# Perceiver layer on eight cores: the first half of the key weights is issued from ScalarE's DMA queue instead of SyncE's

## The chip, the cores and the metric

The kernel runs on all 8 cores of one Trainium2 chip. Its time is the device time of the slowest core in microseconds (us), as a median over runs. Cores 0 to 3 lie on one die, cores 4 to 7 on the other. Beside plain runs there is one profiled execution, from which all spans and rows are taken. A core's span goes from its first to its last instruction.

## The reference

The program computes three residual layers on a batch of 2 with 128 tokens of 512 channels, and a context of 2048 tokens of 512 channels:

```python
x = x + xattn(layernorm(x), ctx, ctx, Wq, bq, Wk, bk, Wv, bv, Wo, bo)   # 16 heads of 32
x = x + attn(layernorm(x), W_Q, W_K, W_V)      # per token, over the 16 heads
x = x + ffn(layernorm(x), W_r, W_k, W_v, mu_r, mu_k)   # mixes each token with the one before
```

Here `xattn` is softmax attention, `softmax((x@Wq+bq) (ctx@Wk+bk)^T / sqrt(32)) (ctx@Wv+bv)`, followed by the output projection. The change touches only the start of this first layer.

## The kernel before

**Tiling.** A core has one of the two batch elements and 33 tokens of it. Its context is laid out twice in SBUF: transposed (`ct_raw`, 16 tiles of 128 context tokens, used for the logits) and in rows (`cr_raw`, for the weighted sums). Both are split into a high and a low part, `ct_hi` by ScalarE (line 700) and `ct_lo` by VectorE (line 931), so that three matmuls in the short float format give nearly full precision (lines 406, 410 and 414).

**The key projection is absorbed into the queries.** The context is never multiplied by the key weights. The queries of a head are laid out in blocks (`q_blk`, line 1012) and are multiplied by the transposed key weights `wkt_sb` (`absorbed(h)`, lines 373 to 385). The result is read out of PSUM as `qp_hi` (ScalarE, line 709) and `qp_lo` (VectorE, line 925), and then the logits of tile after tile are `ct` times `qp`. All of this goes by two halves of the heads: half 0 needs blocks 0 and 1 of the query weights (`wq_sb`, 256 KB each) and `wkt_sb` half 0 (512 KB); half 1 needs blocks 2 and 3 and the other half of `wkt_sb`, and is done while the logits of half 0 run.

**The order at the start.** There is no planner; each engine's program is written out by hand, and semaphores tie them together.

- SyncE issues every load, in this order: `x_cols` (78 KB, line 268), query weights 0 and 1 (line 270), key weights 0 (line 273), context tiles 0, 1 and 2-3 (256, 256 and 512 KB, line 277), query weights 2 and 3, context tiles 4-7 (1024 KB), key weights 1, context tiles 8-11 and 12-15, the constants, and the row context in four parts of 1024 KB.
- TensorE: `warm_up` matmuls on a constant, the means of `x`, more warm-up, the first matmul of `queries(0)` (line 534; it waits for query weights 0), the variances, the rest of `queries(0)`, `queries(1)` (waits for query weights 1), two more warm-up matmuls, `absorbed(0)` (waits for key weights 0 and for `q_set` at 2), `key_bias(0)` (line 392), and then the logits.
- VectorE: the layer norm, and for blocks 0 and 1 of the queries `q_raw` (line 1010) and `q_blk` (line 1012), which sets `q_set`; then `ct_lo` of tile 0, and `qp_lo` in two parts.
- ScalarE waits for `eps_set`, loads the table for Sqrt with one small activation (line 689), waits for the variances and takes their root (line 695), loads the table for Exp, and then does `ct_hi` of tile 0, `qp_hi` in two parts (banks 4-5, then 6-7), and from there `ct_hi` of the next tiles between the read-outs of the logits (`sc`, line 715).

The waits that matter at the start are these:

```python
def absorbed(h):
    pe.wait_ge(in_wkt[h], 16)
    ...
    pe.wait_ge(S["q_set"], (h + 1) * MPH)
def queries(m, ins=range(KT)):
    pe.wait_ge(in_wq[m], 16)
# ScalarE, right before absorbed_high(0, 0):
context_t_high(0)
```

Of the kernel before, what the change touches and what calls it, by code (L numbers as in the profile page):

```python
# [39 lines left out]
MPH = KT // HALVES  # L40
# [29 lines left out]
def perceiver(nc, x, consts, bv, wq, wkt, ctx_t, ctx_r, wv, wo, w_q, w_k, w_v, f_k, f_r, f_v, out):  # L70
    with ExitStack() as ctx:
        def sem(name):
            return ctx.enter_context(nc.semaphore(name))
# [4 lines left out]
        def place(name, shape, dt=F32):  # L78
            n = 2 if dt is BF16 else 4
            for k in shape[1:]:  # L80
                n *= k
            t = nc.alloc_sbuf_tensor_at(name, shape, dt, offset=at[0])
            at[0] += (n + 31) // 32 * 32
            return t
# [56 lines left out]
        wkt_sb = place("wkt_sb", [P, KT, D])  # L141
# [93 lines left out]
        in_wkt = [sem(f"in_wkt{h}") for h in range(HALVES)]  # L235
# [30 lines left out]
        @block.sync  # L266
        def _(sp):
            sp.dma_start(x_cols[:, :], x).then_inc(S["in_x"], 16)
            def query_weights(m):
                sp.dma_start(wq_sb[:, m, :, :], wq[m]).then_inc(in_wq[m], 16)  # L270

            def key_weights(h):
                sp.dma_start(wkt_sb[:, h * MPH:(h + 1) * MPH, :], wkt[h]).then_inc(in_wkt[h], 16)

            def context_t(i):
                a, b = CT_LOADS[i]
                sp.dma_start(ct_raw[:, a:b, :, :], ctx_t[i]).then_inc(in_ct[i], 16)

            query_weights(0)
            query_weights(1)  # L280
            key_weights(0)
            for i in range(3):
                context_t(i)
            query_weights(2)
            query_weights(3)
            context_t(3)
            key_weights(1)
            for i in range(4, len(CT_LOADS)):
                context_t(i)
            sp.dma_start(const[:, :, :], consts).then_inc(S["in_const"], 16)  # L290
            for i, (a, b) in enumerate(CR_LOADS):
                sp.dma_start(cr_raw[:, a:b, :], ctx_r[i]).then_inc(in_cr[i], 16)

            sp.wait_ge(S["qk_mm"], HALVES * NKT)
            for n in TAIL_WEIGHTS:
                sp.dma_start(w_sb[n][:, :, :], dram[n]).then_inc(in_w[n], 16)
                if n == "w_k":
                    sp.dma_start(bv_rows[:, :], bv).then_inc(S["in_bv"], 16)

            for i, n in enumerate(LAST_WEIGHTS):  # L300
                sp.wait_ge(S["pv_mm"], PAIRS + 2 * (i + 1))
                sp.dma_start(w_sb[n][:, :, :], dram[n]).then_inc(in_w[n], 16)
            for h in range(2):
                o = slice(h * KT // 2, (h + 1) * KT // 2)
                sp.wait_ge(S["fin_set"], h + 1)
                sp.dma_start(out[:, o, :], fin[:, o, :]).then_inc(S["stored"], 16)
            sp.wait_ge(S["stored"], 2 * 16)
# [374 lines left out]
        def _(act):  # L682
            warmed = [0]

            def load_table(func):

                if warmed[0]:
                    act.wait_ge(S["act_chain"], warmed[0])
                act.activation(warm[:, :], eps[:, :], func).then_inc(S["act_chain"], 1)
                warmed[0] += 1  # L690

            def deviation(n):
                act.wait_ge(S["var_set"], n + 1)
                d = (std0, std, std)[n]
                act.activation(d[:, 2, :], d[:, 1, :], ACT.Sqrt, bias=eps[:, :]).then_inc(S["std_set"], 1)
# [46 lines left out]

            act.wait_ge(S["eps_set"], 1)
            load_table(ACT.Sqrt)
            deviation(0)
            load_table(ACT.Exp)
            context_t_high(0)
# [671 lines left out]
```

## Time and profile before

| | us |
|---|---|
| median of 3 runs | 150.25 |
| lowest and highest of them | 150.06, 150.59 |
| the profiled execution, its own time | 150.97 |
| its span on the slowest core (core 4) | 149.2 |
| spans of all eight cores | 147.5 to 149.2 |

| engine of core 4 | busy, share of the span |
|---|---|
| TensorE matmul | 141.1 us, 95% |
| TensorE weight load | 137.4 us, 92% |
| VectorE | 116.5 us, 78% |
| ScalarE | 85.9 us, 58% |
| GpSimd | 15.7 us, 10% |

How to read it: the time lies 1.77 us above the span of the slowest core, which is what the execution needs around its first and last instruction. All loads go through one DMA queue (q1) over 16 DMA engines, 19.74 MB in all. Its share of them, 41.8% over the span, says little, as nearly half of the bytes move in the first 40 us, at 300 to 360 GB/s from the fourth of 40 slices on.

### The profile page before, as it was taken

To read this page: it belongs to the slowest core of one execution; us is meant where nothing else is said; L and a number is where in the kernel's file an instruction comes from. 1 tells how busy PE (TensorE), PEld (TensorE's weight loads), DVE (VectorE), ACT (ScalarE), POOL (GpSimd) and SP (SyncE) were. 2 spreads that over 40 slices of the span, in tenths; PEclk is the share of its full clock that TensorE was granted. 3 is DMA by queue.
4 is the path that set the end of the run, shared out by engine and by line. 5 is a ranking of instruction groups with operands and counts; after the bars stand their busy time and mean duration, and the time that the engine had idled before them with its cause. 6 is when DMAs were issued, how large, how long until landed. Compare 5 with 4: busy or idle time off the path is not lost.

```text
span 149.2 us, 3103 instructions; the slowest of 8 cores (147.5 to 149.2 us)
## 1 busy us (share of the span) xinstructions
PE 141.1 (95%) x1274; PEld 137.4 (92%) x1275; DVE 116.5 (78%) x216; ACT 85.9 (58%) x146; POOL 15.7 (10%) x35
## 2 busy tenths in 40 slices
PE   7959999999999999999999999999999979899892
PEld 7849999999999999999999999999999879876891
DVE  0437284989599999798499999999979749777873
ACT  3139345967597478731676684517481448865710
POOL 4200000000000000050000011099100100200000
PEclk9999999999999999999999999999999999999999
DMA  4989999999200000009999800160607000000000
GB/s 91 204 252 359 306 334 323 334 345 327 92 2 4 0 0 0 4 0 275 248 310 283 362 2 4 18 264 0 281 4 277 4 2 4 0 4 0 0 4 18
DMA packets 4189, 19.93 MB, mean 134 GB/s; under 512 B 720, under 2 KB 848, under 8 KB 2256
## 3 DMA queue, kind: packets, MB, share of 16 engines
q1 hardware_dynamic: 4176, 19.74, 41.8%
q8 instruction: 10, 0.16, 0.5%
q14 instruction: 3, 0.02, 0.1%
HBM read 19.68 MB, written 0.07 MB: 132 GB/s over the span
## 4 chain that ended last, share of the span: by engine, by line
PE 85%; DMA 6%; DVE 3%; ACT 2%; issue 2%; SPq 1%; DVEq 0%
PE ps L406 11%; PE ps L410 10%; PE ps L414 10%; PE ps L444 10%; PE ps L450 10%; PE ps L445 10%; DMA wkt_sb<-in_wkt 6%; PE ps L334 4%; PE ps L346 3%; PE ps L382 3%; PE ps L488 3%; PE ps L525 2%; PE ps L358 1%; PE ps L534 1%; PE ps L653 1%
## 5 line engine op out<-in xcount | busy, mean ns | idle before, releaser
L444 PE MATMUL ps<-p_hi,cr_hi 128*128 128x264 f32 x120 | 30.9, 289 | 0.0
L445 PE MATMUL ps<-p_hi,cr_lo 128*128 128x264 f32 x120 | 30.4, 284 | 0.0
L445 PEld LDWEIGHTS ps<-p_hi,cr_lo 128*128 128x128 f32 x120 | 22.7, 189 | 0.0
L444 PEld LDWEIGHTS ps<-p_hi,cr_hi 128*128 128x128 f32 x120 | 22.6, 189 | 0.0
L406 PE MATMUL ps<-qp_hi,ct_hi 128*128 128x264 f32 x128 | 21.7, 290 | 0.0
L410 PE MATMUL ps<-qp_hi,ct_lo 128*128 128x264 f32 x128 | 20.8, 284 | 0.0
L414 PE MATMUL ps<-qp_lo,ct_hi 128*128 128x264 f32 x128 | 20.8, 284 | 0.0
L715 ACT ACTIVATE sc<-ps 128x264 f32<-128x264 f32 x32 | 12.4, 389 | 13.0 <-PE ps L414 12.0
L450 PE MATMUL ps<-p_lo,cr_hi 128*128 128x264 f32 x120 | 19.5, 285 | 0.0
L406 PEld LDWEIGHTS ps<-qp_hi,ct_hi 128*128 128x128 f32 x128 | 17.8, 188 | 0.3 <-ACT qp_hi L709 0.2
L410 PEld LDWEIGHTS ps<-qp_hi,ct_lo 128*128 128x128 f32 x128 | 17.7, 188 | 0.0
L414 PEld LDWEIGHTS ps<-qp_lo,ct_hi 128*128 128x128 f32 x128 | 17.7, 188 | 0.0
L450 PEld LDWEIGHTS ps<-p_lo,cr_hi 128*128 128x128 f32 x120 | 16.6, 189 | 0.0
L931 DVE TENSOR_TENSOR ct_lo<-ct_raw,ct_hi 128x1024 fp32r<-128x1024 f32 (+1 forms) x9 | 9.9, 1104 | 6.4 <-ACT ct_hi L700 6.4
L728 ACT ACTIVATE p_hi<-sc 128x528 fp32r<-128x528 f32 x16 | 10.2, 640 | 8.0 <-PE ps L450 7.8
L970 DVE TENSOR_TENSOR p_lo<-sc,p_hi 128x528 fp32r<-128x528 f32 x16 | 11.3, 705 | 0.3
L721 ACT ACTIVATE sc<-sc 128x528 f32<-128x528 f32 x16 | 10.1, 640 | 2.2 <-DVE sc L966 2.1
L966 DVE TENSOR_TENSOR sc<-sc,shift 128x528 f32<-128x528 f32 x16 | 10.9, 704 | 0.2
L700 ACT ACTIVATE ct_hi<-ct_raw 128x1024 fp32r<-128x1024 f32 (+1 forms) x9 | 8.5, 961 | 3.7 <-DMA ct_raw<-in_ctx_t 3.7
L947 DVE TENSOR_TENSOR top<-top,sc 128x528 f32<-128x528 f32 x12 | 8.5, 712 | 2.6 <-ACT sc L715 2.4
L937 DVE TENSOR_TENSOR cr_lo<-cr_raw,cr_hi 128x1024 fp32r<-128x1024 f32 x8 | 9.8, 1222 | 0.8 <-ACT cr_hi L704 0.6
L979 DVE TENSOR_TENSOR acc<-acc,sc 128x528 f32<-128x528 f32 x12 | 8.4, 702 | 0.1
(213 smaller groups left out, 241.7 us busy)
## 6 DMA issues: line engine op xcount, KB each, us to landing
cr_raw<-in_ctx_r SPq DMA_DIRECT2D x4, 1024.0 KB, 26.1
ct_raw<-in_ctx_t SPq DMA_DIRECT2D x3, 1024.0 KB, 16.3
wq_sb<-in_wq SPq DMA_DIRECT2D x4, 256.0 KB, 7.4
wkt_sb<-in_wkt SPq DMA_DIRECT2D x2, 512.0 KB, 10.6
w_q_sb<-in_w_q SPq DMA_DIRECT2D x1, 1024.0 KB, 7.1
w_k_sb<-in_w_k SPq DMA_DIRECT2D x1, 1024.0 KB, 11.2
wv_sb<-in_wv SPq DMA_DIRECT2D x1, 1024.0 KB, 14.0
wo_sb<-in_wo SPq DMA_DIRECT2D x1, 1024.0 KB, 16.2
```

The costliest lines, as they stand in the source:

```text
L406: pe.matmul(o, ct_hi[:, t, kt, :], qp_hi[:, kt, c], start=kt == 0, stop=False)
L410: pe.matmul(o, ct_lo[:, t, kt, :], qp_hi[:, kt, c], start=False, stop=False)
L414: last = pe.matmul(o, ct_hi[:, t, kt, :], qp_lo[:, kt, c], start=False, stop=kt == KT - 1)
L444: pe.matmul(o, cr_hi[:, t, d], hi, start=t == 0, stop=False)
L445: pe.matmul(o, cr_lo[:, t, d], hi, start=False, stop=False)
L450: last = pe.matmul(o, cr_hi[:, t, d], lo, start=False, stop=t == NKT - 1)
L715: act.activation(sc[:, h, t, :], ps[:, n % 2, 0:HC], ACT.Copy).then_inc(S["s_set"], 1)
L721: act.activation(src, src, ACT.Exp, scale=SCALE).then_inc(S["p_set"], 1)
L728: act.activation(p_hi[:, g % SLOTS, :, :], sc[:, h, 2 * pair:2 * pair + 2, :], ACT.Copy).then_inc(S["p_hi_set"], 1)
L931: dve.tensor_tensor(ct_lo[:, o, :, :], ct_raw[:, o, :, :], ct_hi[:, o, :, :].bitcast(F32), ALU.subtract).then_inc(S["ct_lo_set"], 1)
L966: dve.tensor_tensor(o, o, tiles_over(shift[:, h, :], 2), ALU.add).then_inc(S["sub_set"], 1)
L970: dve.tensor_tensor(p_lo[:, h, 2 * pair:2 * pair + 2, :], sc[:, h, 2 * pair:2 * pair + 2, :], p_hi[:, (h * PAIRS + pair) % SLOTS, :, :].bi ...
```

## The change

The issue of key weights 0 is taken out of SyncE's sequence, where it stood between query weights 1 and context tile 0. ScalarE issues the same transfer on its own DMA queue, after the first table load and before it waits for the variances. The semaphore, the bytes and the places in memory are the same. Key weights 1 stay with SyncE.

```diff
@@ sync
             query_weights(0)
             query_weights(1)
-            key_weights(0)
             for i in range(3):
                 context_t(i)
@@ scalar
             act.wait_ge(S["eps_set"], 1)
             load_table(ACT.Sqrt)
+            act.dma_start(wkt_sb[:, 0:MPH, :], wkt[0]).then_inc(in_wkt[0], 16)
             deviation(0)
             load_table(ACT.Exp)
```

## Rows read from the trace of the kernel before

**Rows 1.** The page's chain that ended last: shares by engine, then by line.

```profile
PE 85%; DMA 6%; DVE 3%; ACT 2%; issue 2%; SPq 1%; DVEq 0%
```

**Rows 2.** The chain of core 4 in order: start us, us, what.

```profile
2.11 8.30 DMA wkt_sb<-in_wkt
...
10.45 2.07 PE ps L382 x16
12.52 0.45 PE ps L392 x4
```

**Rows 3.** Spans of cores: us, mean granted clock.

```profile
core 0: 147.5 us, clock 0.999
core 1: 148.6 us, clock 1.000
core 2: 148.9 us, clock 0.998
...
core 4: 149.2 us, clock 0.999
core 5: 148.1 us, clock 0.997
```

**Rows 4.** Timeline of core 4: start us, us, what [idle before <-releaser].

```profile
1.16 0.90 SPq L270 DMA_DIRECT2D wq_sb<-in_wq  x2
...
2.03 0.20 ACT L689 ACTIVATE warm<-eps 128x1 f32<-128x1 f32 x1
2.11 0.43 SPq L273 DMA_DIRECT2D wkt_sb<-in_wkt  x1
2.58 1.69 SPq L277 DMA_DIRECT2D ct_raw<-in_ctx_t  x3
...
6.77 0.32 ACT L695 ACTIVATE std<-std,eps 128x33 f32<-128x33 f32 x1 [4.54 <-DVE std L917]
...
7.05 0.97 PEld L534 LDWEIGHTS ps<-cen,wq_sb 128*128 128x128 f32 x8 [0.17 <-DMA wq_sb<-in_wq]
...
8.45 0.35 DVE L1012 SCALAR_TENSOR_TENSOR q_blk<-q_raw,x_cols,head_of 128x132 f32<-128x132 f32 x1
...
11.07 0.63 ACT L700 ACTIVATE ct_hi<-ct_raw 128x512 fp32r<-128x512 f32 x1 [2.46 <-DMA ct_raw<-in_ctx_t]
11.72 0.61 ACT L709 ACTIVATE qp_hi<-ps 128x528 fp32r<-128x528 f32 x1
...
12.70 0.30 PEld L406 LDWEIGHTS ps<-qp_hi,ct_hi 128*128 128x128 f32 x2
```

**Rows 5.** Timeline of core 0: VectorE's last query block, key weights used, logits begin.

```profile
8.41 0.36 DVE L1012 SCALAR_TENSOR_TENSOR q_blk<-q_raw,x_cols,head_of 128x132 f32<-128x132 f32 x1
8.88 1.87 PEld L382 LDWEIGHTS ps<-q_blk,wkt_sb 128*128 128x128 f32 x16 [0.50 <-DMA wkt_sb<-in_wkt]
...
11.13 0.30 PEld L406 LDWEIGHTS ps<-qp_hi,ct_hi 128*128 128x128 f32 x2
```

**Rows 6.** Timeline of core 5, the same stretch.

```profile
7.03 0.97 PEld L534 LDWEIGHTS ps<-cen,wq_sb 128*128 128x128 f32 x8 [0.69 <-DMA wq_sb<-in_wq]
...
9.23 1.87 PEld L382 LDWEIGHTS ps<-q_blk,wkt_sb 128*128 128x128 f32 x16 [0.78 <-DMA wkt_sb<-in_wkt]
```

**Rows 7.** Timeline of core 2, the same stretch.

```profile
10.21 1.87 PEld L382 LDWEIGHTS ps<-q_blk,wkt_sb 128*128 128x128 f32 x16 [1.84 <-DMA wkt_sb<-in_wkt]
```

**Rows 8.** The page's DMA queues: packets, MB, share of 16 engines.

```profile
q1 hardware_dynamic: 4176, 19.74, 41.8%
```

**Rows 9.** Windows of core 4: stretch, busy by engine, PEclk, DMA share, GB/s.

```profile
0.00:4.00 4.00, 3.01 (x14) 3.01 (x15) 0.33 (x6) 1.49 (x2) 1.82 (x9) 1.00 0.64 90
4.00:5.00 1.00, 1.00 (x6) 1.00 (x6) 0.49 (x2) 0.00 (x0) 0.71 (x5) 1.00 0.12 45
5.00:8.00 3.00, 2.91 (x22) 2.49 (x21) 1.50 (x6) 1.21 (x2) 0.00 (x0) 1.00 1.07 272
8.00:12.00 4.00, 2.20 (x19) 2.01 (x19) 0.93 (x4) 1.50 (x4) 0.00 (x0) 1.00 0.86 277
...
9.00:10.00 1.00, 0.00 (x0) 0.00 (x0) 0.00 (x0) 0.00 (x0) 0.00 (x0) 1.00 0.77 178
```

**Rows 10.** Chain of core 1 in order: start us, us, what.

```profile
5.59 12.52 DMA ct_raw<-in_ctx_t
18.13 1.07 ACT ct_hi L700
```

## The prediction

> **What bounds the kernel now.** I read the chain of waits first. TensorE holds 85% of it and DMA 6% [rows 1], and in order of time that DMA is one piece, the one this change moves: key weights 0, issued at 2.11 us and used at 10.45 on core 4 [rows 2]. Behind it comes TensorE work without a gap: 2.07 us of `absorbed(0)`, 0.45 us of `key_bias(0)`, and the logits from 12.70 [rows 2, 4].
>
> The second view is the spans of the cores, since the slowest sets the time. Core 4 starts its logits at 12.70 and has 149.2 us; core 0 starts at 11.13 and has 147.5 [rows 3 to 5]. 149.2 − 12.70 = 136.5 and 147.5 − 11.13 = 136.4: from the first logit on both cores need the same, so a microsecond at the start is a microsecond of the span. Core 1 is an exception that matters as a floor: its chain goes through the context tiles 4 to 7, which land at 18.1 [rows 10], and it ends at 148.6 [rows 3].
>
> The third view is the timeline of the start, to see which of two inputs of `absorbed(0)` is late. The queries: on core 4 query weights 1 are in by 7.05, the last `q_blk` ends at 8.45 + 0.35 = 8.80 [rows 4], and core 0 shows that TensorE follows 0.11 us behind it (8.41 + 0.36 = 8.77, start at 8.88) [rows 5]. So from the landing of query weights 1 to `absorbed(0)` are 8.80 + 0.11 − 7.05 = 1.86 us. The key weights: they are late by 10.45 − 8.91 = 1.54 us on core 4, by 10.21 − 8.88 = some 1.3 us on core 2 [rows 5, 7], by 9.23 − 8.91 = 0.3 us on core 5 [rows 6], and by nothing on core 0. The first two are the two slowest cores [rows 3]. A third input sits just behind: context tile 0 is in by 11.07, and ScalarE splits it (0.63 us) before it reads `qp_hi` at 11.72 [rows 4].
>
> **What the change does, part by part.**
>
> SyncE loses one issue of 0.43 us, and its 0.04 us to the next [rows 4]. All that stands behind it is issued 0.47 us earlier: context tiles 0 to 3, query weights 2 and 3, context 4 to 7 and so on. Worth nothing by itself: tile 0 is issued at 2.58 and is in at 11.07, so it waits 8.5 us in the transfer queue and not for its issue [rows 4].
>
> ScalarE gains one issue. It stands behind the table load and one small activation that ends at 2.23, and before a wait that ends at 6.77 after 4.54 us of idling [rows 4]. The same issue took 0.43 us on SyncE, and even three of them with their waits took 1.69 us [rows 4]. By either it ends before 4.0, well ahead of 6.77, so on ScalarE it costs nothing. It would cost its length only if it came after 6.4, and no row puts it there. The transfer is then handed over at about 2.23 (0.12 us later than now), or as early as ScalarE's sequencer can run ahead of its table load, that is near 0.8.
>
> What is left is the order in which the bytes move, and here lies the whole effect. Today one queue carries everything [rows 8], and by issue order query weights 1 (256 KB) go before key weights 0 (512 KB), which go before context tile 0. Afterwards two queues stand before the same 16 engines. To say who is met by whom, I count bytes. By 4.0 us core 4 has moved 4.0 × 90 = 360 KB, in the next microsecond 45 KB [rows 9]; `x` and query weights 0 are 78 + 256 = 334 KB (342 in thousands of bytes, as the rate counts). So about when a transfer handed over near 2.2 to 2.7 can begin, query weights 1 are almost entirely still to move. They will meet the key weights head on.
>
> The trace of before has no two queues that compete, so I bound it. At the lower end query weights 1 keep their place and land at 7.03 to 7.05 [rows 4, 6]: no cost. At the upper end the two share the engines until both are through, and query weights 1 land when key weights 0 land today, since the sum of their bytes is the same: 10.45 on core 4, 10.21 on core 2, 9.23 on core 5 [rows 4 and 2, 7, 6]. Then `absorbed(0)` starts 1.86 us behind: 12.31, 12.07 and 11.09, later than today by 1.86 us on each. Spans: 151.06, 150.8 and 149.96.
>
> How far towards the upper end? The packet count speaks for a strong effect. The 29 transfers of the program have 128 rows and 16 completions each, 29 × 144 = 4176, which is what q1 shows [rows 8]: a packet is a row of one partition. The rows of the key weights are 4 KB, those of the query weights 2 KB. If engines take a packet from each queue in turn, 8 rows of each per engine end together, which is the upper end. Against the full price on the slowest cores: query weights 1 keep a head start of some 0.5 us in the issue (the second half of the 0.90 us that end at 2.06, against a hand-over near 2.2 [rows 4]), and core 4's late landing comes from a slack stretch (178 GB/s at 9 to 10 us [rows 9]) that may come only after query weights 1 are through. I therefore take half of the price on cores 4 and 2 and the full one on core 5 and its like: 149.2 + 0.93 = 150.1, 148.9 + 0.93 = 149.8, and 149.96. The slowest of them is at 150.1 to 150.3, a span longer by 1.0 us.
>
> The Trainium skill has a rule on exactly this: "DMA: Bandwidth & Descriptors", section "Queues, rings and completion order", says in its paragraph on arbitration that each DMA engine goes round between the queues that have work for it, one whole packet at a time. By it alone the sum would be the upper end, +1.86 us. The same page, under "Issuing engines are not separate DMA queues", holds that issuing from several engines saves only the sequencer's time; by that rule the gain here is the 0.43 us that the rows show to be hidden.
>
> Two things beside it. Context tile 0 is needed at 11.07 in any order, because all transfers up to it are the same bytes; with `absorbed(0)` later than today it stops mattering. And TensorE, which does nothing from 9 to 10 us and begins `absorbed(0)` at 10.45, would stand idle until as late as 12.31; the granted clock stayed at 1.00 in the idle microsecond [rows 9], the 2.4 GHz level, and I put nothing on the longer gap, though a lower clock for the first logits would add to the upper end.
>
> **The sum.** Against the profiled execution (150.97 = span 149.2 + 1.77): 150.1 to 150.3 of span, +1.0 us, makes 151.97. The median of the runs shown lies 0.72 under it, so 150.25 + 1.0 = 151.25.
>
> **The rivals.**
>
> *Nothing moves (A).* The engines work in order of arrival across both queues; the key weights are handed over 0.12 us later than today, nothing that counts. For it: rows already waiting are fetched ahead of later ones. Against it: query weights 1 are not through when the key weights arrive (360 KB at 4.0 us [rows 9]). Within 0.1 us of today: 150.2.
>
> *The key weights fall back (B).* They let query weights 1 through but share with context tile 0, and land with it. `absorbed(0)` then starts at about 11.1 on core 4 instead of 10.45: +0.6 us, 150.9. For it: tile 0 is issued 0.47 us earlier. It has the sign of the forecast.
>
> *The start gets quicker (C), the other side.* Between 4 and 5 us all but nothing moves, 45 KB on core 4 against 272 a microsecond later [rows 9]. If that hole belongs to the one queue, and a second one fills it, 45 KB become 272: the rest comes 0.83 us earlier, key weights and tile 0 both. `absorbed(0)` starts at 9.62, logits at 11.87, span 148.4, with core 1's floor at 148.6 − 0.83 = 147.8 [rows 3]: 149.4. It decides from where the queries stay in front: query weights 1 must land by 9.62 − 1.86 = 7.76. A milder form, in which only the key weights come earlier, ends at once: tile 0 at 11.07 holds `qp_hi` to 11.70, the logits start at 12.35, 0.35 us sooner, 149.9, which counts as no change. Against C: the hole comes with the transfers in flight, whose rate afterwards (272 to 277 GB/s) is that of the engines [rows 9] and not of a queue.
>
> **How the numbers follow.** The forecast, query weights delayed by half to all of the price, 0.45; B 0.12; A, with the milder form of C and a delay below 0.45 us, 0.28; C in full 0.15. Single runs of this kernel spread by 0.5 us, so 0.3% (0.45 us) is about what can be told from no change. Faster by more than 0.3% is C: 0.15. Within 0.3%: 0.28. Slower: forecast and B, 0.57. Range 149.7 to 152.2: above, the full price (150.25 + 1.86 = 152.1); below, A and the milder form of C (149.9), and part of C.
>
> **What would show it.** After the change: query weights 1 used later than 7.05 (the second half of line 534's weight loads), `q_blk` ending with them and not at 8.80, and `absorbed(0)` released by VectorE's `q_blk` and no longer by the DMA. On core 0 its start must go from 8.88 to over 9.9. ScalarE's issue should stand near 2.2 and its square root still near 6.8. A would show the same starts on all cores. C would show over 200 GB/s from 4 to 5 us and `absorbed(0)` before 9.7 on core 4. I am wrong if query weights 1 still land by 7.1.

## The result, and the profile after it

The change makes the kernel slower: 153.68 us against 150.38, which is 3.3 us between the medians of four runs each, and a ratio of 1.0191 with a 95% interval of 1.0149 to 1.0233. Runs more than 1.5% above the fastest of their kernel, or with one die slowed, are left out of every ratio and median here. The sign was forecast; the size was not. +1.0 us was predicted, and 153.68 lies outside the range of 149.7 to 152.2.

The spans of the profiled execution of the changed kernel (us, mean granted TensorE clock), to be set beside [rows 3]:

```profile
core 0: 147.8 us, clock 0.998
core 1: 151.4 us, clock 1.000
core 2: 150.1 us, clock 0.989
core 3: 150.7 us, clock 0.984
core 4: 151.8 us, clock 0.995
core 5: 148.4 us, clock 0.996
core 6: 150.7 us, clock 0.989
core 7: 148.3 us, clock 0.998
```

There are two groups: cores 0, 5 and 7 stand where they stood, and five others are at 150.1 to 151.8. The page's DMA queues show that the change did what it says, as a second queue with one transfer (128 rows and 16 completions, 0.52 MB):

```profile
q1 hardware_dynamic: 4032, 19.22, 38.2%
q10 hardware_dynamic: 144, 0.52, 1.2%
```

The chain of core 4 in order (start us, us, what) no longer goes through the key weights, as in [rows 2], but through query weights 0:

```profile
1.17 6.29 DMA wq_sb<-in_wq
...
8.80 2.93 PE ps L533 x14
...
12.64 2.53 PE ps L381 x16
```

Two things are to be seen. Query weights 0 arrive near 7.5, nearly two microseconds late. And the matmuls behind them are slow: 14 of line 533 (534 of the kernel before) take 2.93 us. (The views count two records for each of these matmuls, 16 for the eight of blocks 0 and 1, and so do the counts below.) The timelines of core 4, and of core 0, where it did not happen, show the same with the waits. Core 4:

```profile
0.74 1.28 ACT L688 ACT_TABLE_LOAD   x1 [0.74 <-PEq L1406]
0.74 0.38 SPq L268 DMA_DIRECT2D x_cols<-in_x  x1
0.91 0.38 ACTq L744 DMA_DIRECT2D wkt_sb<-in_wkt  x1
1.17 0.90 SPq L270 DMA_DIRECT2D wq_sb<-in_wq  x2
4.83 1.04 POOL L1311 TENSOR_TENSOR bk_rep<-x_cols,ones_r 128x512 f32<-128x512 f32 x1 [3.50 <-DMA x_cols<-in_x]
7.57 0.50 PEld L533 LDWEIGHTS ps<-cen,wq_sb 128*128 128x128 f32 x2 [0.97 <-issue]
8.38 3.12 PEld L533 LDWEIGHTS ps<-cen,wq_sb 128*128 128x128 f32 x14
9.17 0.32 ACT L694 ACTIVATE std<-std,eps 128x33 f32<-128x33 f32 x1 [6.94 <-DVE std L917]
12.00 0.36 DVE L1012 SCALAR_TENSOR_TENSOR q_blk<-q_raw,x_cols,head_of 128x132 f32<-128x132 f32 x1
12.51 2.67 PE L381 MATMUL ps<-q_blk,wkt_sb 128*128 128x132 f32 x16
15.35 0.30 PEld L405 LDWEIGHTS ps<-qp_hi,ct_hi 128*128 128x128 f32 x2
```

Core 0:

```profile
6.57 1.64 PEld L533 LDWEIGHTS ps<-cen,wq_sb 128*128 128x128 f32 x14
9.16 1.87 PEld L381 LDWEIGHTS ps<-q_blk,wkt_sb 128*128 128x128 f32 x16 [0.49 <-issue]
```

The first four lines of core 4 are the key to it. ScalarE's issue starts at 0.91, not near 2.2: its sequencer handed the transfer over while the engine was still loading its table (0.74 to 2.02). That is 0.26 us before query weights 0 (1.17) and 0.17 us behind `x` (0.74). From issue to landing the key weights take 5.6 us on core 4 (the last number of the row below, from the view of DMA issues), so they are in at 6.5, ahead of the query weights:

```profile
wkt_sb<-in_wkt ACTq DMA_DIRECT2D x1, 512.0 KB, 5.6
```

The weight loads of line 533 take 3.12 us for 14 on core 4 and 1.64 on core 0, a factor of 1.9. The windows of core 2 (stretch, busy by engine, PEclk, DMA share, GB/s) name the cause, the granted clock:

```profile
6.00:7.00 1.00, 0.00 (x0) 0.02 (x1) 0.00 (x0) 0.00 (x0) 0.00 (x0) 1.00 0.97 295
7.00:8.00 1.00, 0.99 (x7) 1.00 (x8) 0.20 (x1) 0.00 (x0) 0.00 (x0) 0.75 1.07 377
8.00:9.00 1.00, 1.00 (x7) 1.00 (x6) 0.46 (x2) 0.85 (x2) 0.00 (x0) 0.50 0.81 293
```

0.50 is the lower of TensorE's two levels, 1.2 GHz instead of 2.4. On core 4 the same column reads 1.00 throughout, though its matmuls are as slow: there the durations are to be believed.

**Two ways to the lower level.** TensorE starts there in every kernel, the one before too. On core 0 of before the first twelve warm-up records take 2.93 us (0.24 us each), and the six behind the means 0.83 (0.14 each):

```profile
0.99 2.93 PE L314 MATMUL ps<-avg 128*128 128x128 f32 x12 [0.99 <-POOL avg L1306]
4.05 0.83 PE L314 MATMUL ps<-avg 128*128 128x128 f32 x6
```

On core 4 of the change the six still take 1.49:

```profile
5.41 1.49 PE L313 MATMUL ps<-avg 128*128 128x128 f32 x6
```

There, and on core 1, `x` was late and the clock had not risen at all before line 533. (Core 4 of before has 1.48 for the six as well, but the first two records of line 534 at 5.72 take 0.43 us, against 0.71 at 7.60 now: there it had risen.) On cores 2 and 6 the six take 0.83, and the clock fell again behind the wait for query weights 0, in which TensorE stood idle for almost 2 us; on core 3 it rose late and fell within line 533.

**The account of core 4**, from its first logit at 12.70 before [rows 4] to 15.35 now, +2.65 us (the span: 149.2 to 151.8). Query weights 0 are first used at 7.57 instead of 5.69: +1.88. From there to `absorbed(0)` it takes 12.47 − 7.57 = 4.90 us. Before it was 3.22 to where the queries were ready (8.91), and then 1.54 of waiting for the key weights: so +1.68 for slow matmuls and −1.54 for a wait that is gone. `absorbed(0)` to the first logit takes 2.88 instead of 2.25: +0.63. The sum is +2.65. So the early key weights gave back all of their own lateness, and two new costs came in: 1.88 us for the late query weights and 1.68 + 0.63 = 2.31 us for the clock.

### The profile page after: what moved, and what is told of

The parts are those of the page before. It is cut to its first block, busy times and chain, and to the rows that moved or that the text cites. A ratio compares the mean times of both kernels' runs of the same rounds, so it can differ in the third digit from the quotient of the medians.

```text
span 151.8 us, 3104 instructions; the slowest of 8 cores (147.8 to 151.8 us)
## 1 busy us (share of the span) xinstructions
PE 144.1 (95%) x1275; PEld 140.2 (92%) x1275; DVE 116.5 (77%) x216; ACT 85.9 (57%) x146; POOL 15.8 (10%) x35
## 4 chain that ended last, share of the span: by engine, by line
PE 87%; DMA 4%; DVE 3%; ACT 2%; issue 2%; SPq 0%; DVEq 0%
PE ps L405 11%; PE ps L409 10%; PE ps L413 10%; PE ps L449 10%; PE ps L443 10%; PE ps L444 10%; DMA wq_sb<-in_wq 4%; PE ps L333 4%; PE ps L533 4%; PE ps L345 3%; PE ps L381 3%; PE ps L487 3%; PE ps L524 2%; PE ps L357 1%; PE ps L323 1%
## 5 line engine op out<-in xcount | busy, mean ns | idle before, releaser
L714 ACT ACTIVATE sc<-ps 128x264 f32<-128x264 f32 x32 | 12.5, 391 | 14.1 <-PE ps L413 13.0
L449 PEld LDWEIGHTS ps<-p_lo,cr_hi 128*128 128x128 f32 x120 | 16.6, 189 | 0.0
L720 ACT ACTIVATE sc<-sc 128x528 f32<-128x528 f32 x16 | 10.1, 641 | 2.9 <-DVE sc L966 2.9
L970 DVE TENSOR_TENSOR p_lo<-sc,p_hi 128x528 fp32r<-128x528 f32 x16 | 11.3, 705 | 0.3
## 6 DMA issues: line engine op xcount, KB each, us to landing
w_v_sb<-in_w_v SPq DMA_DIRECT2D x1, 1024.0 KB, 17.4
```

The costliest lines, as they stand in the source:

```text
L449: last = pe.matmul(o, cr_hi[:, t, d], lo, start=False, stop=t == NKT - 1)
L714: act.activation(sc[:, h, t, :], ps[:, n % 2, 0:HC], ACT.Copy).then_inc(S["s_set"], 1)
L720: act.activation(src, src, ACT.Exp, scale=SCALE).then_inc(S["p_set"], 1)
L970: dve.tensor_tensor(p_lo[:, h, 2 * pair:2 * pair + 2, :], sc[:, h, 2 * pair:2 * pair + 2, :], p_hi[:, (h * PAIRS + pair) % SLOTS, :, :].bi ...
```

## The experiments

**Theory O** (A in two of the expectations): both queues are served nearly in the order of issue; 512 KB issued at 0.91 stand ahead of the query weights and disturb `x`; TensorE then has gaps, and works at half clock on some cores. **The rivals**: a second queue costs by itself (Q); the two are served in turn, as the prediction had it (T); the half clock is no cost of its own.

The chips differed a little, so every run is told as a ratio to runs of before on its own chip. This table has, for the eight cores of each profiled execution, when a stage began (us):

| kernel | key weights 0 issued | `x` used (GpSimd) | query weights 0 used | last `q_blk` | `absorbed(0)` | time, ratio to before |
|---|---|---|---|---|---|---|
| before | 2.11 | 2.7 to 3.2 | 5.0 to 5.9 | 8.1 to 8.7 | 8.6 to 10.5 | 1 |
| the change | 0.91 | 3.6 to 4.8 | 6.1 to 7.7 | 8.7 to 12.0 | 9.2 to 12.5 | 1.0191 |
| e1_after_table | 2.26 | 2.8 to 3.3 | 5.2 to 5.8 | 8.1 to 8.8 | 9.9 to 10.5 | 1.0094 |
| e8_in_its_place | 2.26 | 2.7 to 3.8 | 5.2 to 5.9 | 7.8 to 8.6 | 8.7 to 10.1 | 1.0031 |
| e6_after_wq0 | 3.9 to 5.6 | 2.7 to 3.7 | 5.2 to 5.7 | 8.1 to 8.9 | 13.4 to 17.4 | 1.0549 |
| e4_sync_first | 1.17, SyncE | 2.8 to 3.8 | 7.2 to 10.4 | 10.1 to 14.9 | 10.6 to 15.3 | 1.0259 |
| e5_half | 0.91, half of it | 3.7 to 4.6 | 5.3 to 7.2 | 8.4 to 11.0 | 8.9 to 11.5 | 1.0052 |
| e7_x_scalar | 1.64, SyncE | 4.7 to 5.5 | 5.9 to 7.1 | 8.6 to 10.8 | 9.1 to 11.3 | 1.0048 |
| e9_cold_before | 2.11 | 2.8 to 3.5 | 4.4 to 5.9 | 8.9 to 10.3 | 9.3 to 10.8 | 1.0104 |

### The issue held until the table is loaded

```diff
+            act.wait_ge(S["act_chain"], 1)
             act.dma_start(wkt_sb[:, 0:MPH, :], wkt[0]).then_inc(in_wkt[0], 16)
```

> The change, with ScalarE's issue held until its first small activation has ended: near 2.25 us instead of 0.91. Theory O (what costs is that 512 KB go ahead of, and among, x and query weights 0, because the sequencer ran ahead of its table load; the half clock is a consequence): x is in by about 3.0 again and query weights 0 by 5.6 to 6.3, no core works at half clock at line 533 for long; time 150.3 to 151.6, with query weights 1 later than before as the blind sum had it (+1.0 us). Theory Q (a second queue over the same engines costs by itself, whenever it is filled): query weights 0 still near 7.4 on the slow cores and the time near 153.5.

Measured: 1.0094 (1.0059 to 1.0129), and 1.0088 (1.0055 to 1.0121) when it was repeated on another chip. This is the change as the prediction had imagined it. The timeline of core 2:

```profile
2.26 0.37 ACTq L745 DMA_DIRECT2D wkt_sb<-in_wkt  x1
8.06 0.36 DVE L1013 SCALAR_TENSOR_TENSOR q_blk<-q_raw,x_cols,head_of 128x132 f32<-128x132 f32 x1
9.93 0.63 ACT L699 ACTIVATE ct_hi<-ct_raw 128x512 fp32r<-128x512 f32 x1 [1.51 <-DMA ct_raw<-in_ctx_t]
10.12 1.87 PEld L381 LDWEIGHTS ps<-q_blk,wkt_sb 128*128 128x128 f32 x16 [2.09 <-DMA wkt_sb<-in_wkt]
```

Here `x` and both query weights are as in the kernel before, so the second queue is no cost by itself: Q falls. But the last `q_blk` ends at 8.42 too. Query weights 1 do not meet the key weights at all, against the expectation, which kept the sum of the prediction. What is late are the key weights, and they land behind context tile 0 (9.93), which SyncE now issues at 2.11, just ahead of ScalarE's 2.26. The price of 0.9% came out near the expected one, but by another way, and a part of it is the clock. On core 4, the slowest, TensorE idles for 2.02 us before the key weights are in, and `absorbed(0)` then takes 2.64 us instead of 2.07:

```profile
10.45 2.64 PE L381 MATMUL ps<-q_blk,wkt_sb 128*128 128x132 f32 x16 [2.02 <-DMA wkt_sb<-in_wkt]
12.00:13.00 1.00, 1.00 (x6) 1.00 (x6) 0.71 (x1) 0.26 (x1) 0.00 (x0) 0.50 1.22 414
```

(The second line is of its windows; 0.50 is the granted clock.) Over the ten runs of this kernel that count, the slowest core has a mean granted clock of 0.987 to 0.989 in seven, at 152.33 to 153.29 us, and of 0.995 or 0.997 in the other three, at 151.84 to 152.14. Late key weights alone so cost some 0.6 to 0.9 us over the 151.23 of before on the chip of those three; the rest comes with the clock.

### The issue held, and put in its old place in time

```diff
             query_weights(1)
+            sp.wait_ge(S["in_x"], 16)
             for i in range(3):
                 context_t(i)
@@ scalar: as in the run above
```

> ScalarE's issue held to 2.25 us once more, beside the next kernel. As measured before: key weights in at 9.9 to 10.5 us on all cores, behind context tile 0, and 0.6 to 1.3% over before.

> The same, and SyncE issues context tile 0 and all that follows only once x is in, near 3.0 us, so that ScalarE's issue at 2.25 stands between query weights 1 and tile 0 in time, as it did in one queue. Theory A (both queues are served nearly in the order of issue): the key weights land as before, at 8.6 to 10.4, some 0.8 us earlier than in the run above, the queries are untouched, and the time is within 0.3% of before. Theory T (the queues are served in turn): the key weights still meet query weights 1 and take half of the engines from them: last q_blk later than 9.3 us on most cores, time 0.5% or more over before.

Measured: 1.0031 (1.0002 to 1.0059). The timeline of core 4:

```profile
2.26 0.37 ACTq L746 DMA_DIRECT2D wkt_sb<-in_wkt  x1
3.32 1.28 SPq L277 DMA_DIRECT2D ct_raw<-in_ctx_t  x3
8.35 0.36 DVE L1014 SCALAR_TENSOR_TENSOR q_blk<-q_raw,x_cols,head_of 128x132 f32<-128x132 f32 x1
8.82 1.87 PEld L382 LDWEIGHTS ps<-q_blk,wkt_sb 128*128 128x128 f32 x16 [0.50 <-DMA wkt_sb<-in_wkt]
```

With query weights 1 issued before it and tile 0 behind it, a transfer on the other queue is in when it was in one queue (`absorbed(0)` starts at 8.7 to 10.1 over the cores), and it leaves the queries alone. That is theory O; service in turn (T) asked for a last `q_blk` beyond 9.3. The 0.3% that is left is not at this place. The chain of core 4 runs through context tiles 4 to 7 instead, the floor that core 1 showed before [rows 10]:

```profile
5.95 11.64 DMA ct_raw<-in_ctx_t
```

They are issued at 5.95 here, through the added wait, and at 5.59 on core 1 of before; but they land at 17.59, no later than the 18.11 there. So what makes the 0.3%, whose interval reaches down to 0.02%, is open.

### The issue held until query weights 0 are in

```diff
+            act.wait_ge(in_wq[0], 16)
             act.dma_start(wkt_sb[:, 0:MPH, :], wkt[0]).then_inc(in_wkt[0], 16)
```

> The change, with ScalarE's issue held until query weights 0 are in, near 5.6 us, when SyncE's queue holds context tiles 0 to 3 and query weights 2 and 3, more than 1.5 MB. Theory T (the engines take from both queues in turn): 512 KB at a half to two thirds of some 300 GB/s are 2.6 to 3.5 us, and with 1 to 2 us from hand-over to first bytes and from last bytes to landing the key weights are in at 9.7 to 11, absorbed(0) starts then, time +0.3 to +1.5 us over before. Theory A (in the order of arrival across queues): they land behind all that SyncE has issued, near 14, and the time is 4 us or more above before.

Measured: 1.0549 (1.0463 to 1.0635). The timeline of core 2:

```profile
5.62 0.37 ACTq L745 DMA_DIRECT2D wkt_sb<-in_wkt  x1
...
16.61 2.70 PEld L381 LDWEIGHTS ps<-q_blk,wkt_sb 128*128 128x128 f32 x12 [7.75 <-DMA wkt_sb<-in_wkt]
```

(The view ends at 19 us and shows 12 of the 16 records.) It took 11 us to land 512 KB that had a queue of their own, because SyncE had handed over context tiles 0 to 7 and query weights 2 and 3 before, 2.6 MB. The lower clock adds to the price here too: `absorbed(0)` takes 3.7 to 3.9 us instead of 2.07. Service in turn gave 9.7 to 11 and is out. The Trainium skill has that rule ("DMA: Bandwidth & Descriptors", section "Queues, rings and completion order"); the measurement differs from it here, and decides. Strict order of issue isn't the whole truth either: on cores 1 and 6, issued at 5.45 and 5.51, the key weights were in at 14.5 and 13.9, earlier than on cores 2, 3 and 7 (issued at 5.62, 5.56 and 5.48, in at 16.6, 16.1 and 17.4). And key weights 1, which SyncE issued 0.08 to 0.30 us ahead of them on these five cores, landed behind them, at 18.5 to 18.7. Why is open.

### One queue, the key weights first

```diff
+            key_weights(0)
             query_weights(0)
             query_weights(1)
-            key_weights(0)
```

> No second queue: SyncE issues key weights 0 right behind x, ahead of the query weights. Theory O (order of bytes): x stays at 3.0, since nothing is ahead of it, query weights 0 land behind 512 KB more, at 7.2 to 7.8, later than or as in the change, and the time is 151.5 to 153.7, depending on whether TensorE's gap lowers the clock. Theory Q (it is the second queue): query weights 0 below 6.5 and the time below 151.

Measured: 1.0259 (1.0206 to 1.0312). No second queue, and it is as slow as the change or slower, with query weights 0 used at 7.2 to 10.4 (7.2 to 7.8 was expected, and at most 153.7 us; it took 155.37). On core 4:

```profile
1.17 0.43 SPq L273 DMA_DIRECT2D wkt_sb<-in_wkt  x1
8.09 0.50 PEld L534 LDWEIGHTS ps<-cen,wq_sb 128*128 128x128 f32 x2 [2.75 <-issue]
8.90 3.12 PEld L534 LDWEIGHTS ps<-cen,wq_sb 128*128 128x128 f32 x14
```

So the order alone makes the query weights late. `x` is nearly as in before here (2.8 to 3.8), with 0.43 us between its issue and the next; in the change, with 0.17 us, it came at 3.6 to 4.8.

### Half of the key weights early

```diff
+            act.dma_start(wkt_sb[:, 0:1, :], wkt[0][:, 0:1, :]).then_inc(in_wkt[0], 16)
@@ tensor, in absorbed(h)
-                pe.wait_ge(in_wkt[h], 16)
+                pe.wait_ge(in_wkt[h], 16 if h else 32)
@@ sync, in the place of key_weights(0)
+            sp.dma_start(wkt_sb[:, 1:2, :], wkt[0][:, 1:2, :]).then_inc(in_wkt[0], 16)
```

> Half of key weights 0 (256 KB) issued by ScalarE at 0.91 us, the other half by SyncE in the old place. Order theory: 256 KB instead of 512 stand ahead of query weights 0, so they land at 6.2 to 7.0 instead of 6.1 to 7.7 (5.0 to 5.8 in before); x again a microsecond late; fewer cores at half clock than in the change: +0.4 to +2 us over before. Rival (the mere presence of an early second transfer does all the harm, whatever its size): as the change, +2.5 to +3.2 us.

Measured: 1.0052 (1.0024 to 1.0080). Half of the bytes ahead cost much less than half: query weights 0 come 0.3 to 1.3 us late instead of 1.1 to 1.8, and cores 0, 3 and 5 (spans 150.2, 149.2, 150.1) worked at half clock in line 534, against five. `x` is as late as in the change, so what delays it is not the size of its neighbour.

### Only x from ScalarE

```diff
-            sp.dma_start(x_cols[:, :], x).then_inc(S["in_x"], 16)
@@ scalar, first of all
+            act.dma_start(x_cols[:, :], x).then_inc(S["in_x"], 16)
```

> The kernel before with only x (78 KB) issued by ScalarE, first thing, and SyncE starting with query weights 0, so that every other transfer is issued 0.42 us earlier. Theory O: x is small, the query weights and key weights move up a little, x stays under 3.5 us: -0.4 to 0 us against before. Rival (whatever shares the engines with x makes it late, as in the change where it came at 3.6 to 4.8 us): x lands beyond 3.9, TensorE gets a gap ahead of the means and loses its clock on some cores: +0.5 to +2.5 us.

Measured: 1.0048 (1.0010 to 1.0086), the rival's side. 78 KB that share their moment with query weights 0 come two microseconds late, as on core 6:

```profile
0.73 0.40 ACTq L742 DMA_DIRECT2D x_cols<-in_x  x1
5.48 1.04 POOL L1311 TENSOR_TENSOR bk_rep<-x_cols,ones_r 128x512 f32<-128x512 f32 x1 [4.15 <-DMA x_cols<-in_x]
```

### The clock by itself

More work for TensorE, with the loads of the change, and the same addition to the kernel before as a control:

```diff
-            warm_up(WARM_UPS)
+            warm_up(WARM_UPS + 2)
...
-            warm_up(WARM_UPS // 2)
+            warm_up(WARM_UPS // 2 + 2)
```

> The change, with two more warm-up matmuls ahead of the means and two more behind them, so that TensorE has no gap before x and almost none before query weights 0. Theory O with the clock as a term of its own: on the cores where line 533 took 2.9 us and line 381 up to 2.5 us they take 1.7 and 2.05 again, which gives back 1.5 to 2 us: 151.5 to 152.3; query weights 0 land as late as in the change, near 7.4. Rival (the half clock is bound to the late landing or to the queue, not to TensorE's gaps, or costs nothing at the end): the time stays within 0.5 us of 153.7, or rises by the 1 to 2 us of the added matmuls.

> The kernel before with the same four extra warm-up matmuls: the control for the run above. If they only restore a clock that the change lost, they give nothing here, as line 534 runs at full rate already: 150.0 to 150.8, with core 4 and 2 still held by the key weights. If they help by some other way (a faster clock in all cores), the time falls below 149.8.

Measured: 1.0023 (0.9997 to 1.0049) with the change's loads, 1.0003 (0.9971 to 1.0036) with those of before, where line 534 starts later (5.7 to 6.9) for the added matmuls and the time stays. As the first of these stood on another chip than the change, both were run again side by side:

> The change itself once more, so that it stands on the same chip and beside the same runs of before as the next one. Every theory: 1.5 to 2.3% slower than before.

> The change with the four extra warm-up matmuls again, now beside the change itself. Theory O with the clock as a term of its own: some 2 us below the change, 0.2 to 0.8% above before. Rival (the difference between the two was the chip and not the matmuls): within 0.5 us of the change.

Measured: 154.13 us for the change (1.0174, 1.0089 to 1.0260) and 152.03 with the four matmuls (1.0037, 0.9994 to 1.0080), so 2.1 us are given back. Core 5 in the change, and then with the added matmuls:

```profile
4.56 1.04 POOL L1311 TENSOR_TENSOR bk_rep<-x_cols,ones_r 128x512 f32<-128x512 f32 x1 [3.23 <-DMA x_cols<-in_x]
8.52 0.71 PE L533 MATMUL ps<-cen,wq_sb 128*128 128x96 f32 x2 [1.89 <-DMA wq_sb<-in_wq]
9.52 2.91 PE L533 MATMUL ps<-cen,wq_sb 128*128 128x96 f32 x14
```

```profile
4.29 1.04 POOL L1311 TENSOR_TENSOR bk_rep<-x_cols,ones_r 128x512 f32<-128x512 f32 x1 [2.96 <-DMA x_cols<-in_x]
8.14 0.43 PE L533 MATMUL ps<-cen,wq_sb 128*128 128x96 f32 x2 [0.94 <-DMA wq_sb<-in_wq]
8.66 1.70 PE L533 MATMUL ps<-cen,wq_sb 128*128 128x96 f32 x14
```

The loads are equally late in both (`x` used at 4.3 to 4.6, query weights 0 at 8.1 to 8.5), and the 14 matmuls take 2.91 and 1.70 us. The four matmuls do not always suffice. In the profiled execution, 154.59 us long, core 7 alone still fell to half clock (span 152.8, all others at most 150.2), and two more of the ten, at 154.86 and 155.38, have a core with a mean granted clock of 0.978. The 152.03 is the median of the other seven; with all executions of both kernels the medians are 154.77 and 152.31, 2.5 us apart.

From the other side, the kernel before with fewer warm-up matmuls and all its loads in place:

```diff
-            warm_up(WARM_UPS)
+            warm_up(WARM_UPS // 3)
...
-            warm_up(WARM_UPS // 2)
```

> The kernel before, all loads as they were, without the three warm-up matmuls behind the means and with two instead of six ahead of them. If TensorE's gaps alone set its clock, line 534's sixteen matmuls take some 2.9 us for 14 instead of 1.7 on most cores and absorbed(0) may run slow too, with x and query weights landing at 3.0 and 5.6 as before: +0.5 to +2.2 us (part of it hides behind the key weights on cores 2 and 4). If the late loads are the whole of the change's cost and the clock none of it: no change in time, within 0.3%.

Measured: 1.0104 (1.0071 to 1.0137). On all eight cores the last `q_blk` stands 1.63 or 1.64 us behind the one before it, not 0.49 as on core 0 of before. On core 0:

```profile
5.90 0.71 PE L534 MATMUL ps<-cen,wq_sb 128*128 128x96 f32 x2 [2.29 <-DMA wq_sb<-in_wq]
6.90 3.14 PE L534 MATMUL ps<-cen,wq_sb 128*128 128x96 f32 x14
```

Less work for TensorE ahead of line 534, with no change in the loads, is enough for the half clock. It had not risen yet, as on cores 1 and 4 of the change. The Trainium skill says, in "TensorE: Matmul & The Clock Gate", section "Part 1: The HAM clock gate", that the lower clock is the default and that activity lifts it. The rows agree: 3.14 us for the 14 records here, 1.70 with all the warm-up matmuls.

None of these kernels beats the one before; the nearest is that with the four added matmuls and the old loads, at no difference.

## Why the prediction was wrong

**Right:** the key weights were the end of the chain on cores 2 and 4, and a microsecond at the first logit is one of the span (151.8 − 15.35 = 136.45 now). The issue costs ScalarE nothing (0.38 us at 0.91). After the change `absorbed(0)` waits for the queries and not for the key weights, and the kernel is slower. That these two came true is in part luck, as the mechanism they were to follow from did not act.

**The hand-over, taken at 2.23 us.** This step failed first, and the size of the result hangs on it. It was read off the end of ScalarE's small activation; the text named "near 0.8" as the other bound, and then priced only the first. The issue came at 0.91, and the transfer stood before both query weights. Held to 2.26, the change costs 0.9%; let go at 0.91, 1.7 to 1.9%.

**Query weights 1 meet the key weights head on, +1.86 us in full.** This mechanism failed. With the hand-over that it assumed, the queries kept their time on all eight cores, and the key weights were late instead, behind tile 0: what the prediction had as rival B, at +0.6 us (150.9). It measures 0.6 to 0.9 us where the clock stays up, and some 1.4 us in the median, with the clock. The argument from 128 rows in each transfer and from engines that take packets in turn fell with it. Rival A had the order of arrival right, but it gave "no change": it had the wrong hand-over, and it left out that tile 0 is now issued ahead of the key weights.

**Query weights 0, taken as safe.** They counted as moved by 4.0 us. They were the late ones, by 1.88 us on core 4, and `x` with them.

**The clock, put at nothing.** The text saw that a longer idle stretch might lower it, and added no number. It is the larger part: 1.68 + 0.63 = 2.31 us on core 4, and 2.1 us of the time between the two kernels that were run side by side. In the change the gaps that mattered were not the one in view (before `absorbed(0)`), but those ahead of the means and of query weights 0, which late loads open. With the issue held to 2.26 it was the one in view. The reading behind the zero, a granted clock of 1.00 in the idle microsecond [rows 9], is also weaker than it looked, as that column can read 1.00 on a core whose matmuls are slow.

**The signs that were named.** "On core 0 over 9.9" was wrong (9.16), as were the issue near 2.2 and the square root near 6.8 (0.91 and 9.17).

## What to carry to other kernels

A transfer moved to another engine's queue keeps no place: it goes in at the moment when that engine's sequencer reaches the instruction, which runs ahead of the work in front of it unless a wait holds it, and in these runs what was issued clearly before it, on either queue, mostly went first. So count the bytes ahead of each critical load by issue time over all queues. Then look what TensorE does while it waits for the first loads, since a gap there can cost more than the late load itself.

## What the runs showed of the hardware that was not expected

- ScalarE's queue issued a DMA at 0.91 us, while its table load (0.74 to 2.02) and an activation stood ahead of it in the program.
- Two hardware queues over the same 16 engines are served nearly by order of issue: 512 KB issued at 5.62 us landed at 16.6, behind 2.6 MB of the other queue. Small leads are not safe: key weights 1 of that run, issued 0.08 to 0.30 us ahead on five cores, landed behind, while the 0.15 us of context tile 0 in e1_after_table held.
- The exception is `x`: issued first by 0.17 us it still came up to 1.8 us late, and with query weights 0 at the same moment more than 2. What sets this is open.
- TensorE begins at the lower level in every kernel here (the first twelve warm-up records of before take 2.93 us), and what it does while the first loads arrive decides when it rises: six more records in 0.83 us on core 0 of before, in 1.49 on core 4 of the change.
- Half clock costs 1.2 us over the 14 matmuls of line 533 (2.91 against 1.70), and the column of the granted clock can read 1.00 throughout on a core where the durations show the lower level (core 4 of the change, all cores of e9_cold_before).
